# Summing the two rotated parts of q in PSUM during the turn, in place of a VectorE addition in SBUF

## What was changed

The addition for q (`add_q`) is taken out of VectorE's list. `turn_qk` waits for the end of the rotation (`rotate`) instead of `add_q`, and for q each transpose becomes two matmuls against the identity that accumulate in the same PSUM columns: `first` starts the sum, `second` ends it. k is turned as before, since GpSimd scales its sum.

```diff
     "DVE": [
-        ("low_y",), ("ssq", K, 0), ("rotate", K, 0), ("add_k", 0), ("rotate", Q, 0), ("ssq", K, 1), ("ssq", Q, 0), ("add_q", 0), ("rotate", K, 1),
-        ("add_k", 1), ("rotate", Q, 1), ("add_q", 1), ("ssq", Q, 1), ("local_max", 0), ("local_max", 1), ("share", 0), ("local_max", 2), ("share", 1),
+        ("low_y",), ("ssq", K, 0), ("rotate", K, 0), ("add_k", 0), ("rotate", Q, 0), ("ssq", K, 1), ("ssq", Q, 0), ("rotate", K, 1),
+        ("add_k", 1), ("rotate", Q, 1), ("ssq", Q, 1), ("local_max", 0), ("local_max", 1), ("share", 0), ("local_max", 2), ("share", 1),
...
         def turn_qk(l, c, hf):
-            pe.wait_ge(*(done["scale_k"].of(l, hf) if c == K else done["add_q"].of(l, hf)))
+            pe.wait_ge(*(done["scale_k"].of(l, hf) if c == K else done["rotate"].of(l, c, hf)))
             empty(pe, "turn_qk", l, c, hf)
             for pr in range(2):
                 for t in range(T):
-                    mm = pe.transpose(bank("turn_qk", l, c, hf)[:, pr * N + t * P:pr * N + (t + 1) * P], first[:, c, hf, t, pr * P:(pr + 1) * P], ident)
+                    to = bank("turn_qk", l, c, hf)[:, pr * N + t * P:pr * N + (t + 1) * P]
+                    if c == K:
+                        mm = pe.transpose(to, first[:, c, hf, t, pr * P:(pr + 1) * P], ident)
+                    else:
+                        pe.matmul(to, first[:, c, hf, t, pr * P:(pr + 1) * P], ident, start=True, stop=False)
+                        mm = pe.matmul(to, second[:, c, hf, t, pr * P:(pr + 1) * P], ident, start=False, stop=True)
             mm.then_inc(done["turn_qk"].sem, 1)
...
-        def add_q(l, hf):
-            dve.wait_ge(*done["rotate"].of(l, Q, hf))
-            dve.tensor_tensor(first[:, Q, hf], first[:, Q, hf], second[:, Q, hf], ALU.add).then_inc(done["add_q"].sem, 1)
```

## What the kernel has to compute

```python
def rotate_half(x):
    x1, x2 = jnp.split(x, 2, axis=-1)
    return jnp.concatenate([-x2, x1], axis=-1)

def rotary_xpos(q, k):
    ...
    q = q * cos * scale + rotate_half(q) * sin * scale
    k = k * cos / scale + rotate_half(k) * sin / scale
    return (q, k)

def _layer(x, wqkv, qs, ksc, wo, lg, lb, w1, b1, w2, b2):
    h = shift_token(x)
    qkv = h @ wqkv
    q, k, v = jnp.split(qkv, 3, axis=-1)      # 8 heads of 64
    ...
    q = l2norm(q) * qs
    k = l2norm(k) * ksc
    q, k = rotary_xpos(q, k)
    o = local_attention(q, k, v)              # window 128, softmax
    x = x + o @ wo
    ...
```

## The kernel as it stood

| | |
|---|---|
| time, median of 3 runs (lowest to highest) | 160.96 us (160.54 to 161.37) |
| the profiled execution's own time | 161.06 us |
| its span, slowest core (all cores) | 159.2 us (155.0 to 159.2) |
| busy: TensorE, VectorE, ScalarE, GpSimd | 137.0, 84.5, 83.3, 65.5 us |
| the sum for q in SBUF (L1064), x4 | 0.678 to 0.693 us each |
| `turn_qk` (L636), 32 transposes | median 0.273 us each, overlapping |
| `share` product (L1082), x32 | 12.5 us in all, mean 0.432 us |
| busy 108 to 118 us (10 us): TensorE, VectorE | 8.05, 9.51 us |
| busy 122 to 140 us (18 us): TensorE, VectorE | 17.08, 10.60 us |

### One profiled run, no edit

One profiled execution on the slowest core, in us unless ns is written; L12 is line 12 of the kernel. 1 busy time (PEld: TensorE's weight loads), 2 busy tenths in 40 slices (PEclk: granted clock), 3 DMA queues, 4 the chain that ended last, 5 costly groups with the idle time before them and its releaser, 6 DMA issues. The chain is left out here.

```text
span 159.2 us, 2816 instructions; the slowest of 8 cores (155.0 to 159.2 us)
## 1 busy us (share of the span) xinstructions
PE 137.0 (86%) x950; PEld 99.1 (62%) x950; DVE 84.5 (53%) x258; ACT 83.3 (52%) x298; POOL 65.5 (41%) x62
## 2 busy tenths in 40 slices
PE   7469988799998996688998999999654989989993
PEld 2157763444454984455885998498432668959981
DVE  0412269771355299887427242329989773371501
ACT  1102436555911696697754567268753786441530
POOL 3203005999942189500002784847993000110600
PEclk9956999999999999978999999999996599999998
DMA  4799999600000247100000046010000000000001
GB/s 117 209 310 326 312 335 343 231 2 4 2 2 16 54 135 199 62 0 0 4 0 0 2 145 212 27 49 4 4 0 0 0 2 0 4 0 0 4 0 66
DMA packets 5992, 12.66 MB, mean 80 GB/s; under 512 B 606, under 2 KB 2138, under 8 KB 5978
## 3 DMA queue, kind: packets, MB, share of 16 engines
q1 hardware_dynamic: 5402, 11.75, 23.5%
q10 hardware_dynamic: 576, 0.73, 1.6%
HBM read 11.69 MB, written 0.26 MB: 75 GB/s over the span
## 5 line engine op out<-in xcount | busy, mean ns | idle before, releaser
L499 PE MATMUL ps<-warmer 128*128 128x512 bf16 x74 | 21.5, 408 | 1.2 <-DVE warmer L947 1.2
L880 POOL TENSOR_TENSOR rstd<-veps,mhalf 128x1 f32<-128x1 f32 x8 | 4.5, 571 | 43.8 <-DVE veps L958 40.8
L904 POOL TENSOR_TENSOR wqkv_lo<-wqkv_landed,wqkv_hi 128x1024 fp32r<-128x1024 f32 x6 | 14.2, 2380 | 15.1 <-ACT wqkv_hi L778 15.0
L923 POOL TENSOR_TENSOR rnorm<-ssq,mhalf 128x8 f32<-128x8 f32 x8 | 14.7, 1849 | 8.4 <-DVE ssq L1056 8.1
L824 ACT ACTIVATE xprobs<-xprobs,nm 128x128 f32<-128x128 f32 (+1 forms) x32 | 14.3, 450 | 6.8 <-DVE nm L1072 6.8
L806 ACT ACTIVATE sq<-ps 128x64 f32<-128x64 f32 x64 | 13.3, 292 | 5.1 <-PE ps L613 4.1
L907 POOL TENSOR_TENSOR w_lo<-w_landed,w_hi 128x768 fp32r<-128x768 f32 (+1 forms) x8 | 13.5, 1707 | 3.0 <-ACT w_hi L778 2.8
L657 PE MATMUL ps<-early,xprobs 128*128 128x128 f32 x48 | 9.7, 337 | 5.7 <-DVE xprobs L1082 5.7
L806 ACT ACTIVATION_READ_ACCUMULATOR sq<-ps 128x1 f32 x64 | 13.2, 279 | 0.0
L1072 DVE CUSTOM_DVE_ANT_0 xprobs<-ps,late,rnorm 128x128 f32<-128x128 f32 (+1 forms) x32 | 11.9, 412 | 2.1 <-issue 1.1
L1082 DVE TENSOR_TENSOR xprobs<-xprobs,part 128x128 f32<-128x128 f32 (+1 forms) x32 | 12.5, 432 | 0.6
(11 more groups left out here) (123 smaller groups left out, 310.9 us busy)
## 6 DMA issues: line engine op xcount, KB each, us to landing
wqkv_landed<-in_wqkv SPq DMA_DIRECT2D x6, 512.0 KB, 8.3
w_landed<-in_w SPq DMA_DIRECT2D x2, 768.0 KB, 11.5
w<-in_w SPq DMA_DIRECT2D x2, 768.0 KB, 18.7
w_landed<-in_w SPq DMA_DIRECT2D x2, 640.0 KB, 11.9
wo<-in_wo SPq DMA_DIRECT2D x2, 512.0 KB, 19.1
late<-in_late SPq DMA_DIRECT2D x1, 976.0 KB, 15.3
wkq<-in_wk SPq DMA_DIRECT2D x1, 512.0 KB, 7.8
wkq<-in_wq SPq DMA_DIRECT2D x1, 512.0 KB, 10.3
```

The costliest lines, as they stand in the source:

```text
L499: pe.matmul(bank.psum[WARM][:, :], warmer[:, 0:P], warmer[:, :], start=True, stop=True)
L904: pool.tensor_tensor(lo, raw, hi.bitcast(F32), ALU.subtract).then_inc(done["low_w"].sem, 1)
L923: pool.tensor_tensor(rnorm[:, c, hf].rearrange("p t h -> p (t h)"), ssq[:, c, hf], mhalf[:, :], ALU.pow).then_inc(done["power"].sem, 1)
```

## Timing with the edit

The edit saved 1.5% of the run time.

| | before | after |
|---|---|---|
| time, median (lowest to highest), 4 runs each | 161.17 us (160.54 to 161.56) | 158.88 us (158.38 to 159.66) |
| ratio, 95% interval | | 0.9851 (0.9804 to 0.9899) |
| span of the profiled execution, mean of 8 cores | 157.1 us | 155.6 us |
| granted TensorE clock, by core | 0.943 to 0.967 | 0.964 to 0.989 |

A forecast was written before the change was run, and what follows sets the result against it. The prediction took VectorE to bound the kernel where the change acts. Gains of 0.7 us in the first layer and 0.9 in the second sum to 1.6: 160.96 - 1.6, about 159.4 us, range 158.4 to 160.7.

The forecast's parts named there:

- local_max starts 0.6 to 1.0 us earlier: First layer: without two VectorE additions of about 0.6 us each, VectorE's first local_max starts 0.6 to 1.0 us earlier.
- each turn of q grows by some 0.45 us: TensorE: four added matmuls per turn of q, at a pitch of about 0.11 us, cost some 0.45 us.
- the turn of k: TensorE's turn of k's second half comes about 0.4 us earlier, as GpSimd's scaling takes 1.04 us, not 1.43.
- about 0.7 us gained in the first layer: First layer: of local_max's earlier start, about 0.7 us reaches TensorE's chain.
- an earlier first share may get ahead of the subtraction: Second layer: share 0 may precede GpSimd's w1b subtraction, the next share meeting it; gain 0.4 to 1.6 us, say 0.9.
- the strongest case against: Both layers: TensorE's added 1.8 us eats the 1.2 to 1.6 us gain, the stall only moves; time 161.3 us.

## Looking back

### Why the prediction was right in direction and wrong in its account

The main cause: the change makes the kernel faster because GpSimd, not VectorE, sets when the second layer's attention can go on from its first probabilities. The removed VectorE additions, two SBUF inputs each, had run beside GpSimd's powers and its scaling of k and lengthened them (4.08 us against 3.48, and 1.43 against 1.04). GpSimd's 3.0 us subtraction for w1b, which holds up VectorE's first `share` (the division by the softmax sum), therefore ends about 1.1 us earlier, and TensorE's first turn of the probabilities (turn_probs) in that layer comes 15.18 us after ScalarE's first square of that layer, from which all times here are counted, instead of 16.17. A power of 1.00 us put ahead of that subtraction in the changed kernel brought it back to 16.00. With the subtraction cut from both kernels the change saved nothing: 81.09 us against 80.69 from the first square of the first layer to the output projection of the second, and 159.14 us against 156.92 in time. The second part is TensorE's clock. TensorE's wait for that share was 2.96 us and the clock fell behind it; in the changed kernel the wait is 0.75 us, because it ends earlier and because the dearer turn of q fills it, and the fall is shorter (six cores) or absent (two). Of the second layer's gain of 1.5 us at the median core 1.0 is the earlier end of the wait and 0.5 the clock; where the clock stayed up in both, the layer ended at 30.44 us in the changed kernel and at 31.43 to 31.46 in the kernel before with that wait filled by matmuls, 0.99 us apart. With the dearer turns alone, the additions kept, the second layer gained 0.6 us and turn_probs stayed where it was. The first layer, which has no such subtraction, comes out nearly even, 0.2 us less: the dearer turns cost it 0.7 us and the steadier clock gives 0.9 us back in six cores of eight.

Point by point:

- Said: VectorE bounds the kernel where the change acts, and without the additions local_max starts 0.6 to 1.0 us earlier. VectorE was indeed busy without a gap, but part of that was being held up by GpSimd. The small operation between the second addition and local_max took 1.01 us beside the scaling of k and takes 0.15 without it. The forecast start was wrong for the changed kernel: it starts 0.27 us later in the first layer and 0.11 later in the second, and what VectorE waits for (2.38 us) is TensorE. With the additions gone and the turns left as transposes it did start 1.0 us earlier, so what the removal frees was sized rightly, and what TensorE's added matmuls cost was not.
- Said: each turn of q grows by some 0.45 us, from a row with "x8" and 1.05 us that was read as eight matmuls. This is the term that was mis-sized, threefold: a turn grew from 0.60 to 1.95 us, by 1.35. That row is four matmuls. An f32 matmul of 128 columns is recorded as two instructions with a pitch of 0.11 us, so it costs 0.22 (the eight issued for a turn are recorded as sixteen); a transpose is one such instruction. The source has the count (a call of that function issues 2 x 2), and the row must be held against it. The Trainium skill, page "FP8 and Floating Point Precision", section "TensorE Precision Notes", has true FP32 take 4 passes through the array. The trace is in line with it: as an estimate, 4 x 128 columns at the granted 2.4 GHz are 0.213 us, and 0.22 was measured.
- Said: GpSimd's scaling of k, 1.43 us beside an addition, would take 1.04. Right, 1.04 measured. Missed: the two powers ahead of it, which the other addition ran beside, 4.08 to 3.48 us. Together they are 1.0 us of GpSimd's chain, and it is this chain, not the turn of k, by which the gain came.
- Said: about 0.7 us gained in the first layer. At the median core it was 0.2. Where the clock was undisturbed before (two cores of eight) the layer grew by 0.7 us, from 28.74 to 29.43; the six others had been at 29.6 with a stretch at the lower clock, which the changed kernel does not have in that layer.
- Said: an earlier first share may get ahead of the subtraction, 0.4 to 1.6 us gained in the second layer, most likely 0.9. The gain is 1.5 us, inside the range, by another way, which is luck: share did not get ahead of the subtraction, it took 2.00 us instead of 3.10, since the subtraction ended earlier. 1.0 us comes from that and 0.5 from the clock.
- Said, as the strongest case against: the stall only moves and TensorE's added work eats the gain. Its first half was borne out with the additions gone and the turns left as transposes: local_max came 1.0 us earlier than before, share took 2.98 us beside the same subtraction, and turn_probs came only 0.17 us earlier than in the changed kernel. Its second half held in the first layer, where the dearer turns cost 0.7 us, and not in the second, where they lie in TensorE's wait.
- Not foreseen: the clock. With eight matmuls put into TensorE's 2.96 us wait in the kernel before, and nothing else moved, turn_probs stayed at 16.17 us and the layer ended 1.4 us earlier, at 0.9915 of the time (0.9866 to 0.9964). With the dearer turns alone, the additions kept, the time was 0.9934 of before although TensorE had 5.4 us more to do (four turns by 1.35).

The sum was 1.6 us, of which the 0.7 of the first layer came out as 0.2 and the 0.9 of the second as 1.5 by a mechanism that was not foreseen, while TensorE's cost was three times what it was put at. That a sum with these errors in it came out near the right size is luck. 2.4 us was measured (interval 1.6 to 3.2), of which the traces account for 1.4 at the median core; the remaining 1.0 us stays open.

### What to carry to other kernels

When work is taken off VectorE, ask what ran beside it on GpSimd: an operation with two SBUF inputs lengthens GpSimd's, and the order of GpSimd's list may carry that to a place far behind. Count matmuls in the source before a row's duration is divided by its count; for f32 a transpose and a matmul against the identity differ by a factor of two. Where TensorE stands idle for about 3 us and the clock falls behind it, matmuls that fill the wait are worth trying early: here they brought the second layer 1.4 us, where the whole change brought it 1.5.

### What the runs showed of the hardware

- A VectorE operation between two SBUF tensors and a GpSimd operation can hold each other up. The f32 addition of 0.69 us lengthened a pair of powers of 128x8 by 0.60 us and the scaling by 0.39; the subtraction of 3.07 us held two products that take 0.63 us alone, so that they took 3.10, and the scaling of 1.43 us held a 128x8 operation that takes 0.15 alone, so that it took 1.01. VectorE's multiplications with one input in PSUM took 0.68 us beside GpSimd's scaling (at 109.55 us of the kernel before) as without it. The Trainium skill, page "SBUF — State Buffer", section "SBUF: two separate sides", calls the port pair that the two share an exclusive lock: of a VectorE operation with two SBUF inputs and a GpSimd operation that reads SBUF, the one that starts first has it for its whole length. The trace agrees: the addition at 110.53 us began 0.08 us before the powers and ended 0.60 us after they began, and they took 0.60 us longer.
- After TensorE's wait of 2.96 us the granted clock was 0.50 (121 to 126 us, core 1), and the eight matmuls of a pair of heads took 1.65 us against 0.93 to 1.12. With the wait down to 1.24 us by filler matmuls it stayed at 1.00 in six of eight cores. In the changed kernel it fell behind a wait of only 0.75 us in six cores (0.50 from 122 to 125 us in core 0).
- In two of eight cores of the changed kernel the second layer ended at 30.4 us and in six at 31.3, with identical starts of turn_probs. The same program's clock fell in some cores and not in others.
